# Keeping all twelve tiles of a norm, shift and blur kernel on chip

## What was changed

All twelve tiles get a place of their own, and SyncE issues the tables, twelve loads and then twelve stores. The room comes from smaller buffers: tiles 2 and 5 (row taps on TensorE) are normalised in two halves in one half-sized buffer, the second after TensorE has read the first; the normalised image of tile 1 lies where tile 11 will, so load 11 waits for tile 1's row taps; the row blur of tile 1 goes to PSUM; and only one pair of diagonals is kept. The order of work on ScalarE changes (the square pass of tile 4 comes after the normalisation of tile 1, for one), tile 8's statistics move to VectorE and tile 9's to ScalarE.

```diff
...
-SLOTS = 11
+SCRATCH = 1024
+SLOTS = 12
 TILE_POSITIONS = [(9, 11), (10, 22), (17, 23), (3, 21), (15, 19), (16, 18),
                   (14, 20), (1, 5), (2, 4), (0, 6), (7, 13), (8, 12)]
 NORM_ORDER = [0, 1, 2, 4, 5, 3, 7, 8, 9, 10, 6, 11]
-BUFFER = {0: 0, 1: 1, 2: 0, 4: 1, 5: 0, 3: 2, 7: 1, 8: 2, 9: 1, 10: 2, 6: 0, 11: 1}
+NORMALISE_ORDER = [(0, 0), (1, 0), (2, 0), (4, 0), (2, 1), (5, 0), (3, 0), (7, 0), (8, 0), (5, 1),
+                   (9, 0), (10, 0), (6, 0), (11, 0)]
+BEFORE = {4: 0, 5: 2, 3: 4, 7: 2, 8: 3, 9: 7, 10: 8, 6: 9, 11: 5}
 STORE_ORDER = [0, 1, 4, 2, 3, 7, 8, 5, 9, 10, 6, 11]
 TENSOR_ROWS = [2, 5]
 VECTOR_ROWS = [t for t in STORE_ORDER if t not in TENSOR_ROWS]
-VECTOR_STATS = [0, 1, 2, 5, 9]
+VECTOR_STATS = [0, 1, 2, 5, 8]
...
-    NORMED = [1 + max((H - SHIFT[t][0]) * PITCH[t] for t in range(TILES) if BUFFER[t] == n)
-              for n in range(1 + max(BUFFER.values()))]
-    BLURRED = max((H - SHIFT[t][0]) * PITCH[t] for t in VECTOR_ROWS)
+    def normed_size(t):
+        return 1 + (H - SHIFT[t][0]) * PITCH[t] // (2 if t in TENSOR_ROWS else 1)
+    LAST_SLOT = (TILES - 1) * HW
+    ON_A, ON_C, ON_D = (0, 4, 3, 8, 10), (2, 5, 11), (7, 9, 6)
+    BLURRED_AT = max(normed_size(t) for t in ON_A)
+    C_AT = BLURRED_AT + max(normed_size(t) - 1 for t in VECTOR_ROWS if t != 1)
+    D_AT = C_AT + max(normed_size(t) for t in ON_C if t != 2)
     WIDE = W + 1
-    WORK = max(sum(NORMED) + BLURRED, 2 * (1 + H * WIDE))
+    WIDE_SIZE = 1 + H * WIDE
+    MOVES_AT = WIDE_SIZE
+    WORK = max(C_AT + normed_size(2), D_AT + max(normed_size(t) for t in ON_D))
...
-        tiles = sb("tiles", [P, SLOTS, HW])
+        tiles_room = sb("tiles", [P, LAST_SLOT + WIDE_SIZE])
...
-        spare = sb("spare", [P, max((1 + 2 * len(TENSOR_ROWS)) * P, BITS * 3 * PAIRS)])
+        diagonal = sb("diagonal", [P, 3, P])
...
-            return t if t < SLOTS else slot(STORE_ORDER[t - SLOTS])
+            return t
...
-            at = sum(NORMED[:BUFFER[t]])
-            return work[:, at:at + 1 + (H - SHIFT[t][0]) * PITCH[t]]
+            if t == 1:
+                return tiles_room[:, LAST_SLOT:LAST_SLOT + normed_size(t)]
+            at = 0 if t in ON_A else C_AT if t in ON_C else D_AT
+            return work[:, at:at + normed_size(t)]
         def by_rows(flat, start, t):
-            return flat[:, start:start + (H - SHIFT[t][0]) * PITCH[t]].rearrange("p (y x) -> p y x", x=PITCH[t])
+            return flat[:, start:start + normed_size(t) - 1].rearrange("p (y x) -> p y x", x=PITCH[t])
         def rowblur(t):
-            if t in TENSOR_ROWS:
+            if t in TENSOR_ROWS or t == 1:
                 return rowblur_ps[:].rearrange("p n y x -> p (n y) x")
-            return by_rows(work, sum(NORMED), t)
-        def wide(a, start=1):
-            at = a * (1 + H * WIDE) + start
-            return work[:, at:at + H * WIDE].rearrange("p (y x) -> p y x", x=WIDE)
+            return by_rows(work, BLURRED_AT, t)
...
-        def wait_normed(engine, t):
-            engine.wait_ge(normed_done, rank(t) + 1)
+        def wait_normed(engine, t, part=-1):
+            engine.wait_ge(normed_done, NORMALISE_ORDER.index((t, part % parts(t))) + 1)
...
-                if t >= SLOTS:
-                    sp.wait_ge(stored[STORE_ORDER[t - SLOTS]], 16)
+                if t == TILES - 1:
+                    sp.wait_ge(last_slot_free, 1)
                 sp.dma_start(tiles[:, slot(t), :], x[t]).then_inc(loaded[t], 16)
             def store(t):
                 wait_blurred(sp, t)
                 sp.dma_start(out[t], tiles[:, slot(t), :]).then_inc(stored[t], 16)
-            for t in range(SLOTS):
+            sp.dma_start(table[:], tables).then_inc(table_in, 16)
+            for t in range(TILES):
                 load(t)
-            for t in STORE_ORDER[:2]:
-                store(t)
-            for t in range(SLOTS, TILES):
-                load(t)
-            for t in STORE_ORDER[2:]:
+            for t in STORE_ORDER:
...
-                pe.wait_ge(diagonals_done, 2 * len(TENSOR_ROWS))
-                wait_normed(pe, t)
-                if n:
-                    wait_blurred(pe, TENSOR_ROWS[n - 1])
+                pe.wait_ge(diagonals_done, 2 * (n + 1))
+                wait_normed(pe, t, part)
+                wait_blurred(pe, TENSOR_ROWS[n - 1] if n else 1)
                 flat, cols = normed_flat(t), W - SHIFT[t][1]
                 rows = (H - SHIFT[t][0]) // parts(t)
-                for i in range(rows * part // BANK_ROWS, rows * (part + 1) // BANK_ROWS):
+                for i in range(rows // BANK_ROWS):
                     y = slice(i * BANK_ROWS, (i + 1) * BANK_ROWS)
-                    to = rowblur_ps[:, i]
+                    to = rowblur_ps[:, rows * part // BANK_ROWS + i]
                     nc.tensor.matmul(to[:, :, 0:seen(t)], diagonal[:, 0], by_rows(flat, 1, t)[:, y, 0:seen(t)],
                                      start=True, stop=False)
-                    nc.tensor.matmul(to[:, :, 0:cols - 1], diagonal[:, 2 + 2 * n], by_rows(flat, 1, t)[:, y, 1:cols],
+                    nc.tensor.matmul(to[:, :, 0:cols - 1], diagonal[:, 2], by_rows(flat, 1, t)[:, y, 1:cols],
                                      start=False, stop=False)
-                    last = nc.tensor.matmul(to[:, :, 0:seen(t)], diagonal[:, 1 + 2 * n],
+                    last = nc.tensor.matmul(to[:, :, 0:seen(t)], diagonal[:, 1],
...
                 row_taps(2, 0)
+                variance(5)
                 row_taps(2, 1)
-                variance(5)
                 means(4)
...
-            act.dma_start(table[:], tables).then_inc(table_in, 16)
             act.dma_start(row, plan_row).then_inc(table_in, 16)
             act.dma_start(diagonal[:, 0], identity).then_inc(diagonals_in, 16)
...
-            def normalise(t, general=False):
+            def shift_of(t):
                 n = rank(t)
-                act.wait_ge(scaled, rank(t) + 1)
+                act.wait_ge(scaled, n + 1)
                 nc.scalar.activation(shift[:, t:t + 1], nmean_g[:, finished_in(t), t:t + 1], ACT.Identity,
                                      scale=scale[:, t:t + 1]).then_inc(shifted, 1)
                 act.wait_ge(shifted, n + 1)
-                if general:
-                    act.wait_ge(moved, MOVES_READY + n * GENERAL_STEPS)
-                    to, (rows, cols) = wide(0)[:, :, 0:W], (0, 0)
+            def normalise(t, part=0):
+                n = rank(t)
+                if part == 0:
+                    shift_of(t)
+                    act.wait_ge(edge_done, n + 1)
                 else:
-                    act.wait_ge(edge_done, n + 1)
-                    rows, cols = SHIFT[t]
-                    to = by_rows(normed_flat(t), 1, t)[:, :, 0:W - cols]
-                nc.scalar.activation(to, image(t)[:, rows:H, cols:W], ACT.Identity, bias=shift[:, t:t + 1],
+                    wait_rows(act, t, part - 1)
+                rows, cols = SHIFT[t]
+                first = rows + part * (H - rows) // parts(t)
+                end = rows + (part + 1) * (H - rows) // parts(t)
+                nc.scalar.activation(by_rows(normed_flat(t), 1, t)[:, :, 0:W - cols], image(t)[:, first:end, cols:W],
+                                     ACT.Identity, bias=shift[:, t:t + 1], scale=scale[:, t:t + 1]).then_inc(normed_done, 1)
...
                 mean_pass(4)
-                square_pass(4)
                 root(1)
                 normalise(1)
+                square_pass(4)
                 mean_pass(6)
                 square_pass(6)
                 root(2)
-                normalise(2)
+                normalise(2, 0)
                 root(4)
                 normalise(4)
                 mean_pass(7)
                 square_pass(7)
-                mean_pass(8)
-                square_pass(8)
+                mean_pass(9)
+                normalise(2, 1)
+                square_pass(9)
                 root(5)
-                mean_pass(10)
-                normalise(5)
                 root(3)
+                normalise(5, 0)
                 normalise(3)
                 root(7)
-                square_pass(10)
                 normalise(7)
                 root(8)
                 normalise(8)
+                mean_pass(10)
+                normalise(5, 1)
+                square_pass(10)
                 mean_pass(11)
...
             def zero_edge(t):
-                n = rank(t)
-                before = [q for q in NORM_ORDER[:n] if BUFFER[q] == BUFFER[t]]
-                if before:
-                    wait_rows(dve, before[-1])
+                if t in BEFORE:
+                    wait_rows(dve, BEFORE[t])
                 nc.vector.memset(normed_flat(t)[:, 0::PITCH[t]], 0.0).then_inc(edge_done, 1)
-            def make_diagonals():
-                dve.wait_ge(diagonals_in, 16)
-                for n, t in enumerate(TENSOR_ROWS):
-                    for side in range(2):
```

(159 more changed lines are left out.)

## The program it belongs to

```python
def _gn(v, G=32, eps=1e-5):
    g = v.reshape(B_, G, C_ // G, H_, W_)
    m = jnp.mean(g, axis=(2, 3, 4), keepdims=True)
    s = jnp.var(g, axis=(2, 3, 4), keepdims=True)
    return ((g - m) / jnp.sqrt(s + eps)).reshape(v.shape)
...
off_round = jnp.round(offset)
out = _displace(inp, off_round)          # shifted image, zero outside
frac = offset - off_round
kern = jnp.exp(-(dx * dx + dy * dy) / (2.0 * SIGMA ** 2))
kern = kern / jnp.sum(kern, axis=(1, 2), keepdims=True)
out = conv(out, kern)                    # 3 x 3, one kernel per channel
...
x = x + conv_layer(_gn(x), L0_conv_offset)
```

## Baseline

| | before |
|---|---|
| median time | 157.25 us (157.07 to 158.41) |
| profiled execution, its own time | 158.13 us |
| its span on the slowest core (core 3) | 156.3 us |
| spans of the eight cores | 152.3 to 156.3 us |
| mean granted TensorE clock | 0.825 to 0.838 |
| busy: VectorE, ScalarE, TensorE | 76%, 51%, 32% |
| moved by DMA | 50.54 MB, mean 323 GB/s |
| issue to landing, load and store (median) | 37.2 us, 16.0 us |

### Profiler output for the unedited kernel

The page is one execution under the profiler, slowest core; times in us unless marked ns, Lnnn a source line. Parts: engine busy times, 40 slices in busy tenths (PEclk is TensorE's granted clock), DMA queues, the critical chain, the costliest instruction groups (busy, mean ns, idle before and its releaser), DMA issues.

```text
span 156.3 us, 1007 instructions; the slowest of 8 cores (152.3 to 156.3 us)
## 1 busy us (share of the span) xinstructions
PE 49.5 (32%) x296; PEld 31.5 (20%) x296; DVE 118.9 (76%) x202; ACT 79.1 (51%) x68; POOL 0.2 (0%) x4
## 2 busy tenths in 40 slices
PE   0000000310042401499998137999505100000000
PEld 0000000210042400444444134565305100000000
DVE  2008899996999589999999999999997699970000
ACT  3001300009999999959999979599303333000000
POOL 0000000000000000000000000000000000000000
PEclk9999999999999999999999755599975555555555
DMA  4999999999999999999999989999999999999970
GB/s 101 256 343 307 332 302 373 312 348 356 348 323 335 348 327 352 335 331 398 402 235 264 281 289 430 369 340 346 352 373 352 340 335 365 348 348 346 335 325 29
DMA packets 3755, 50.54 MB, mean 323 GB/s; under 512 B 545, under 2 KB 674, under 8 KB 674
## 3 DMA queue, kind: packets, MB, share of 16 engines
q1 hardware_dynamic: 3456, 50.33, 95.2%
q10 hardware_dynamic: 290, 0.10, 0.5%
HBM read 25.27 MB, written 25.17 MB: 323 GB/s over the span
## 4 chain that ended last, share of the span: by engine, by line
DVE 66%; issue 11%; DMA 7%; ACT 4%; DVEq 0%; ACTq 0%; another core or an unknown queue 0%
DVE tiles L670 17%; DVE pieces L572 14%; DVE tiles L666 12%; DVE work L651 8%; DMA work<-plan_row 7%; DVE work L645 7%; ACT work L443 3%; DVE mask L557 1%; DVE mean_var L579 1%; ACT shift L430 1%; DVE scale L611 1%; DVE apart L602 1%; DVE apart L599 1%; DVE var_i L604 0%; DVE nmean_g L597 0%
## 5 line engine op out<-in xcount | busy, mean ns | idle before, releaser
L417 ACT ACTIVATE unread<-tiles,nmean_i 128x4096 fp8e4<-128x4096 f32 x7 | 26.0, 3708 | 0.2
L670 DVE SCALAR_TENSOR_TENSOR tiles<-work,ratio,tiles 128x1568 f32<-128x1568 f32 (+13 forms) x20 | 25.1, 1254 | 0.5
L410 ACT ACTIVATE unread<-tiles 128x4096 fp8e4<-128x4096 f32 x7 | 25.2, 3606 | 0.2
L572 DVE BATCH_NORM_STATS2 pieces<-tiles 128x6 f32<-128x512 f32 x40 | 24.5, 679 | 0.4 <-DMA tiles<-x 0.3
L311 PE MATMUL nmean_ps<-nmean_i,mask 128*64 128x1 f32 x112 | 8.4, 222 | 47.8 <-DVE m_i L584 31.3
L311 PEld LDWEIGHTS nmean_ps<-nmean_i,mask 128*64 128x64 f32 x112 | 8.0, 180 | 48.6 <-DVE m_i L584 31.3
L443 ACT ACTIVATE work<-tiles,shift,scale 128x1536 f32<-128x1536 f32 (+7 forms) x12 | 17.5, 1456 | 0.4
L645 DVE SCALAR_TENSOR_TENSOR work<-work,ratio 128x1568 f32<-128x1568 f32 (+6 forms) x10 | 12.8, 1281 | 6.3 <-ACT work L443 5.9
L311 PE MATMUL var_ps<-var_i,mask 128*64 128x1 f32 x112 | 8.6, 244 | 27.7 <-DVE var_i L604 21.0
L423 ACT ACTIVATE std<-var_ps,tapsum_eps,tapsum 128x1 f32<-128x1 f32 x12 | 4.1, 341 | 23.8 <-PE var_ps L311 23.8
L350 PE MATMUL rowblur_ps<-work,spare 128*128 128x512 f32 (+1 forms) x24 | 13.6, 656 | 0.0
(11 more groups left out here) (40 smaller groups left out, 28.1 us busy)
## 6 DMA issues: line engine op xcount, KB each, us to landing
tiles<-x SPq DMA_DIRECT2D x12, 2048.0 KB, 37.2
out<-tiles SPq DMA_DIRECT2D x12, 2048.0 KB, 16.0
spare<-identity ACTq DMA_DIRECT2D x1, 64.0 KB, 17.2
table<-tables ACTq DMA_DIRECT2D x1, 36.0 KB
work<-plan_row ACTq DMA_DIRECT2D x1, 0.6 KB
```

The costliest lines, as they stand in the source:

```text
L410: nc.scalar.activation(unread[:], tiles[:, slot(t), :], ACT.Identity, scale=-1.0 / HW, accum_out=nmean_i[:, t:t + 1], saturate=False).then ...
L417: nc.scalar.activation(unread[:], tiles[:, slot(t), :], ACT.Square, bias=nmean_i[:, t:t + 1], accum_out=m2_i[:, t:t + 1], saturate=False). ...
L572: nc.vector.bn_stats(pieces[:, i, :], pieces_of(t)[:, i, :]).then_inc(pieces_done, 1)
L670: ins = nc.vector.scalar_tensor_tensor(y, b, ratio[:, (tap + 1) // 2, 2 * t + 1:2 * t + 2], y, ALU.mult, ALU.add)
```

## Measured

The edit cost 5.4% of the run time.

The changed kernel takes 166.03 us (median; 165.52 to 166.50), where the kernel before takes 157.25: the ratio is 1.0535, with a 95% interval of 1.0500 to 1.0571. It is slower by 8.8 us.

A forecast was written before the change was run, and what follows sets the result against it. Transfers were taken to bound the kernel: 2.0 us gained from lost transfer time, less 0.2 for the tables, took 157.25 to about 155.4 us, range 153.0 to 158.0, if stores kept up.

The forecast's parts named there:

- the wait of the twelfth load: In the kernel before, load twelve waits 13.4 us for the first store to land and is issued at 82.06 us.
- the removed dip: Four transfer slices from 78.2 to 93.8 us at 235 to 289 GB/s; removing the loss was to give 2.0 us.
- the 1.8 that the prediction gave the change: Whole kernel: the forecast net gain, 157.25 less 1.8, for about 155.4 us.
- The time at which the transfers want tile 2: Stores from 78.9 us, one each 6.0 us, so tile 2, the fourth, is wanted at 96.9 us.
- just in time: Tile 2's store: ready at 94.5 us, wanted at 96.9 us.
- The time at which tile 2 is ready: Second half near 79.7 us, TensorE's matmuls end at 87.5, VectorE's taps take about 7: ready at 94.5 us.
- TensorE's nine pairs of matmuls: Second half of tile 2: some 0.86 us per pair at granted clock 1.00, ending at 87.5 us.
- VectorE's remaining taps: After TensorE's matmuls for tile 2: about 7 us on VectorE, making the tile ready at 94.5 us.
- the strongest way to the other side: Gap between tile 2's halves drops the clock to 0.5, pairs take about 1.6 us, tile 2 near 101, time 158.9 us.
- looked up tile 11: The last store: tile 11 wanted near 144.6 us, ready at 139.84 us in the kernel before.
- The 0.2 us for the tables ahead of the loads: Kernel start: tables issued ahead of the first load may cost 0.2 us.

The follow-up runs named there:

- all three edits: Changed kernel with tile 2's second half before tile 9's mean pass, tile 5's scale later, tile 10's passes back and tile 5's second half earlier: 156.25 us.

## Afterwards

### Why the prediction was wrong

The main cause of the measured outcome: two tiles became ready too late for their stores, and the transfers, which bound the kernel, stood still for 7.8 us (94 to 103 us) and 4.9 us (127 to 132 us). They were late because ScalarE's new order put statistics ahead of work that others waited for, and because a normalisation in halves made ScalarE and TensorE wait for each other. With three edits to the order of ScalarE and VectorE alone, and all buffers, loads and stores as changed, the kernel took 156.25 us against 166.03, and was 1.2% faster than the kernel before, which took 157.89 beside it.

- **That the transfers bound the kernel, and that the wait of the twelfth load cost some of their time: right, and undersized.** The prediction valued the removed dip at 2.0 us. From 72 to 94 us the changed kernel moved 371 GB/s and the kernel before 311, which is 1.3 MB or 3.7 us. The term was taken from the mean rates of loads alone and stores alone; around the end of the loads (78.1 to 86.3 us; the last load landed at 82.2, with two stores issued before 67) the changed kernel moved 406 GB/s. The gain exists, but can be had only if the stores are ready. That the kernel with all three edits came out 1.6 us faster than the kernel before, near the 1.8 that the prediction gave the change, is partly luck: the larger gain of the transfers was cut by more than 3 us in which they still stood idle.
- **The time at which the transfers want tile 2: 96.9 us was forecast, about 94 was measured.** It follows from the same term: faster transfers want their next tile sooner. This alone took away the slack of 2.4 us that "just in time" rested on.
- **The time at which tile 2 is ready: the step that failed.** The prediction said 94.5 us, and it was 102.4. All three terms of that sum were too small. Tile 2 is normalised in two halves, and the prediction let ScalarE have the second one ready near 79.7 us, although the order in the diff puts the mean pass of tile 9 (3.6 us) in front: the half ended at 83.2, 3.5 later. It took TensorE's nine pairs of matmuls at 0.86 us each, 7.7 in all; but TensorE had paused for 4.9 us, the granted clock was 0.50 when it went on, and the pairs took 10.9, 3.2 more. And it gave VectorE's remaining taps about 7 us, where they took 8.1 (94.26 to 102.37). That makes 7.8 of the 7.9 us. Beside this chain lay a wait that the prediction did not see: VectorE takes the scale of tile 5 ahead of tile 2's column taps, while ScalarE computes its root only after two passes over tile 9, so VectorE waited 4.2 us for it.
- **What each of these was worth.** Taking the scale of tile 5 later changed nothing alone (166.12 us), as VectorE then waited 7.2 us for the row taps. Normalising the half ahead of the mean pass gave 2.1 us (163.96), and VectorE then waited 5.0 us for the scale of tile 5; both together gave 5.4 (160.68). Two waits lay side by side, and each hid part of the other. Filling TensorE's pause with seven matmuls of no use kept the clock at 1.00 and gave 2.3 us (163.70).
- **The fall of the clock was named as the strongest way to the other side, with tile 2 ready near 101 us and a time of 158.9.** The mechanism was there, and the 101 came near the measured 102.4 by luck: that way let all nine pairs run slowly (14.4 us) and had no delay of the half, where the pairs took 10.9 us and the half came 3.5 late. The price was far too small. With the delay of tile 5 repaired and tile 2 ready at 101.7, the kernel took 161.72 us, 3.8 above the kernel before beside it (157.89), where 1.65 was forecast. The granted clock was 0.50 from 83.3 us, after the pause, with 1.83 us between the first pairs and 0.86 in steady work, and it did not fall once the pause was filled. The Trainium skill, "TensorE: Matmul & The Clock Gate", Part 1, says that TensorE's clock has two states, 1.2 GHz when it has been idle and 2.4 GHz when it has been busy. By that rule, the trace agrees.
- **A step that was missing: the tiles behind tile 2.** The prediction worked out when tile 2 is ready and looked up tile 11 in the trace of the kernel before, and did neither for the rest. Tile 5, the eighth to be stored, was ready at 132.0 us, 12.9 later than before, since ScalarE's passes over tile 10 had moved behind the normalisation of tile 8: ScalarE idled 12.3 us and then was late with the second half of tile 5 (VectorE waited 3.1 us) and with tile 11's sums (1.2 us). With only those passes put back to where they were before the change, the kernel took 161.72 us, 4.3 less. That is nearly half of the loss, and no line of the prediction spoke of it.
- **The 0.2 us for the tables ahead of the loads** were not measured apart. VectorE's wait at the start fell from 10.0 us to 0.6, but at the end of tile 4 its lead was only 0.4 us (82.9 against 83.3): it waited for loads instead, 6.8 us in all over the kernel.

What stays open: how much of the idle transfers left in the best run (3 us before tile 2's store, 1.5 behind it) comes from the halves themselves. A whole buffer for tile 2 beside twelve resident tiles was not tried. Nor were the exchanged statistics of tiles 8 and 9 and the row blur of tile 1 in PSUM undone alone; the kernel that beats the one before still has them all.

### What to carry to other kernels

When a kernel bound by transfers gets them in a better order, its stores are wanted earlier: write down for every tile when it is ready and when it is wanted, not for one or two alone. Work cut into halves to save room makes a chain from engine to engine and back; whatever stands in front of the second half in an in-order engine is added to it, and a matmul engine that pauses meanwhile may come back at half its clock, as it did here after 4.9 us. If an experiment on one wait changes nothing, another wait may have taken over; try both edits together before ruling one out.

### What the runs showed of the hardware

Adding matmuls of no use made the kernel faster: 163.70 us against 166.03, with the granted clock at 1.00 throughout the second half of tile 2's row taps, where it had been 0.50 for the first 5 us. With a pause of 1.34 us ahead of that half, in another run, the clock stayed at 1.00; with 4.9 us it did not.

The transfers ran above their steady 335 to 357 GB/s where the last loads and the first stores overlapped: 438 GB/s in one slice of the changed kernel, 433 from 78.0 to 83.3 us in the run with the filled pause. It was not one core at the cost of its neighbour: from 78.1 to 86.3 us of its own span every one of the eight cores of the changed kernel moved 402 to 416 GB/s. The dip of the kernel before was on all cores too: in the same window, with the twelfth load issued at 82.1 us behind two stores, they moved 242 to 304 GB/s.

The Trainium skill, "DMA: Bandwidth & Descriptors", section "Where 436 GB/s comes from", gives 435 GB/s as the ceiling of the fabric and about 358 as a core's share of HBM. The steady rates of these traces agree with the second figure; the overlap is above it on all cores, and at 438 and 433 near the first. No run here shows why.
